# Attention with layer norm on one core: weighted values to the end of odd slots, projections to even slots, maxima transposed in mid-slot

## The diff under test

The weighted values of two tiles move from the end of even slots to the end of odd ones, and with them the work that goes behind them. The row sums get END in place of START, so that they come behind the weighted values of the same slot. The projections move to the even slots. The transposition of the maxima gets a place MID of its own, between the products for the maxima and the third score. Where a slot has one (5, 13, 21, 29), ScalarE and VectorE take the projection of the slot before at place 0. `SPREAD` moves from (18, 0) to (19, 2). `X_HIGH`, `X_LOW`, `CENTRE`, `SQUARES`, `RESCALE` and `AFFINE` stay as they are.

```diff
@@ -57,19 +57,20 @@
 
 
 LAST, CUR, NEXT = "last", "cur", "next"
-START, END = 0, 1
+
+START, MID, END = 0, 1, 2
 
 
 FILL = [
-    (1, START, "rowsum", 3, LAST), (1, END, "outproj", 0, LAST), (2, END, "outproj", 2, LAST),
-    (3, END, "outproj", 1, LAST), (5, START, "maxrow", 1, CUR), (5, END, "outproj", 3, LAST),
-    (6, END, "mean", 0, LAST), (7, END, "v", (0, 1), NEXT), (9, START, "rowsum", 0, CUR),
-    (9, END, "qk", 0, NEXT), (10, END, "var", 0, LAST), (11, END, "v", (1, 2), NEXT),
-    (13, START, "maxrow", 2, CUR), (13, END, "qk", 1, NEXT), (15, END, "qk", 2, NEXT),
-    (17, START, "rowsum", 1, CUR), (17, END, "qk", 3, NEXT), (19, END, "v", (3, 2), NEXT),
-    (21, START, "maxrow", 3, CUR), (21, END, "v", (5, 2), NEXT), (23, END, "v", (7, 1), NEXT),
-    (25, START, "rowsum", 2, CUR), (25, END, "qk", 4, NEXT), (27, END, "qk", 5, NEXT),
-    (29, START, "maxrow", 0, NEXT), (29, END, "qk", 6, NEXT), (31, END, "qk", 7, NEXT),
+    (0, END, "outproj", 0, LAST), (1, END, "rowsum", 3, LAST), (2, END, "outproj", 1, LAST),
+    (3, END, "outproj", 2, LAST), (4, END, "outproj", 3, LAST), (5, MID, "maxrow", 1, CUR),
+    (5, END, "mean", 0, LAST), (6, END, "v", (0, 1), NEXT), (8, END, "qk", 0, NEXT),
+    (9, END, "rowsum", 0, CUR), (10, END, "qk", 1, NEXT), (11, END, "var", 0, LAST), (12, END, "v", (1, 2), NEXT),
+    (13, MID, "maxrow", 2, CUR), (14, END, "qk", 2, NEXT), (16, END, "qk", 3, NEXT),
+    (17, END, "rowsum", 1, CUR), (18, END, "v", (3, 1), NEXT), (20, END, "v", (4, 2), NEXT),
+    (21, MID, "maxrow", 3, CUR), (22, END, "v", (6, 2), NEXT), (24, END, "qk", 4, NEXT),
+    (25, END, "rowsum", 2, CUR), (26, END, "qk", 5, NEXT), (28, END, "qk", 6, NEXT),
+    (29, MID, "maxrow", 0, NEXT), (30, END, "qk", 7, NEXT),
 ]
 
 FIRST = [
@@ -79,9 +80,11 @@
     (30, END, "qk", 6, NEXT), (30, END, "qk", 7, NEXT),
 ]
 
+EARLY = [slot - 1 for slot, where, _, _, _ in FILL if where == MID]
+
 X_HIGH, X_LOW = {(1, 0): (0, 1)}, {(1, 0): (0, 1)}
 CENTRE, SQUARES = {(8, 2): (0,), (9, 0): (1,)}, {(9, 0): (0,), (9, 4): (1,)}
-SPREAD = (18, 0)
+SPREAD = (19, 2)
 RESCALE, AFFINE = {(24, 2): (0,), (25, 0): (1,)}, {(25, 0): (0,), (25, 4): (1,)}
 
 SPLIT_AT = {5: 1, 7: 2, 9: 3}
@@ -446,8 +449,8 @@
         def _(act):
             def projected(turn, u):
 
-                for slot, place, kind, i, whose in turn.fill:
-                    if (slot, place) != (u, END):
+                for slot, where, kind, i, whose in turn.fill:
+                    if (slot, where) != (u, END):
                         continue
                     n = turn.filled(kind, i)
                     pair = turn.whose(whose)
@@ -475,7 +478,7 @@
             def others(turn, u, place):
                 p, last = turn.pair, turn.pair.plus(-1)
                 for slot, where, kind, i, whose in turn.fill:
-                    if kind == "maxrow" and (u, place) == (slot, 0):
+                    if kind == "maxrow" and (u, place) == (slot, 2 if where == MID else 0):
                         n = turn.filled(kind, i)
                         act.wait_ge(x_filled, n + 1)
                         if not turn.edge(-1):
@@ -484,10 +487,8 @@
                     if kind == "mean" and (u, place) == (slot + 1, 0):
                         act.wait_ge(x_filled, turn.filled(kind, i) + 1)
                         act.activation(stat_q[:, :], x_bank(turn, turn.filled(kind, i))[:, 0:QUARTER], ACT.Copy).then_inc(x_freed, 1)
-                if place == 2 and u > 0:
+                if u > 0 and place == (0 if u - 1 in EARLY and not turn.edge(-1) else 2):
                     projected(turn, u - 1)
-                elif place == 2 and LAST in turn.has:
-                    projected(turn_at(p.off - 1), SLOTS - 1)
                 if NEXT in turn.has:
                     for t in X_HIGH.get((u, place), ()):
                         act.wait_ge(x_loaded, p.plus(1).at(N_X, N_X))
@@ -548,7 +549,7 @@
                         continue
                     n = turn.filled(kind, i)
                     pair = turn.whose(whose)
-                    if kind == "qk" and place == 1:
+                    if kind == "qk" and place == (0 if slot in EARLY and not turn.edge(-1) else 1):
                         g, qk, half = i // 4, i // 2 % 2, i % 2
                         hi, lo = (parts[:, qk, k, half * HALF:(half + 1) * HALF] for k in range(2))
                         dve.wait_ge(qk_hi, pair.at(4 * GROUPS, i + 1))
@@ -574,7 +575,7 @@
             def row_sums(turn, u, place):
 
                 for slot, _, kind, i, whose in turn.fill:
-                    if kind != "rowsum" or u != slot:
+                    if kind != "rowsum" or u != slot + 1:
                         continue
                     n = turn.filled(kind, i)
                     pair = turn.whose(whose)
@@ -604,12 +605,9 @@
 
             def others(turn, u, place):
                 last, nxt = turn.pair.plus(-1), turn.pair.plus(1)
-                if u > 0:
-                    projected(turn, u, place)
-                elif LAST in turn.has:
-                    projected(turn_at(turn.pair.off - 1), SLOTS, place)
-                for slot, _, kind, i, whose in turn.fill:
-                    if kind == "maxrow" and (u, place) == (slot, 0):
+                projected(turn, u, place)
+                for slot, where, kind, i, whose in turn.fill:
+                    if kind == "maxrow" and (u, place) == (slot, 1 if where == MID else 0):
                         dve.wait_ge(max_hi_made, turn.whose(whose).at(STEPS, i + 1))
                         dve.tensor_tensor(max_lo[:, :], x_bank(turn, turn.filled(kind, i))[0:CHUNKS, 0:P],
                                           max_hi[:, :].bitcast(F32), ALU.subtract).then_inc(x_freed, 1)
@@ -802,23 +800,23 @@
                     for i in range(2):
                         for mh in range(2):
                             max_half(turn, u, i, mh)
+                    users(turn, u, MID)
                     if CUR in turn.has:
                         scores(p, u, 2)
-                    if u % 2 == 1 or CUR not in turn.has:
+                    if u % 2 == 0:
                         users(turn, u, END, 0)
                     if CUR in turn.has:
                         scores(p, u, 3)
-                    if u % 2 == 1 or CUR not in turn.has:
+                    if u % 2 == 0:
                         users(turn, u, END, 1)
-                    if u % 2 == 0:
-                        for b in (u - 2, u - 1):
-                            if u > 0 and CUR in turn.has:
+                    else:
+                        for b in (u - 3, u - 2):
+                            if b >= 0 and CUR in turn.has:
                                 weighted(p, turn.parity, b)
-                            elif u == 0 and LAST in turn.has:
+                            elif b < 0 and LAST in turn.has:
                                 weighted(p.plus(-1), 1 - turn.parity, SLOTS + b)
-                        if CUR in turn.has:
-                            users(turn, u, END, 0)
-                            users(turn, u, END, 1)
+                        users(turn, u, END, 0)
+                        users(turn, u, END, 1)
 
             turns(emit)
```

## The program it belongs to

```python
qkv = jnp.einsum('balc,adc->bald', xa, W_in) + b_in
q, k, v = jnp.split(qkv, 3, axis=-1)            # 8 heads of 32
scores = jnp.einsum('balhd,bamhd->bahlm', q * dh ** -0.5, k)
attn = jax.nn.softmax(scores, axis=-1)
o = jnp.einsum('bahlm,bamhd->balhd', attn, v).reshape(b, A, L, c)
o = jnp.einsum('balc,adc->bald', o, W_out) + b_out
y = o + xa
mu = jnp.mean(y, axis=-1, keepdims=True)
var = jnp.mean((y - mu) ** 2, axis=-1, keepdims=True)
y = (y - mu) * jax.lax.rsqrt(var + EPS) * gamma + beta
```

## Where the time went without the edit

| | |
|---|---|
| time, median of 3 runs | 4220.36 us (4220.16 to 4221.17) |
| the profiled execution | 4218.68 us, span 4216.9 us, granted clock 0.991 |
| TensorE busy | 4132.9 us (98%) |
| GpSimd busy | 3713.6 us (88%) |
| VectorE busy | 3270.1 us (78%) |
| ScalarE busy | 2696.9 us (64%) |
| TensorE waiting for the sums of GpSimd (L732) | 9.5 us, 31 times |
| TensorE waiting for exponentials (L674) | 15.1 us, 57 times |
| ScalarE idle ahead of an exponential, around a projection (six rows between 1085 and 1097 us) | 0.30 to 0.49 us |

### One profiled run, no edit

One profiled execution on the slowest core, in us unless ns is written; L12 is line 12 of the kernel. 1 busy time (PEld: TensorE's weight loads), 2 busy tenths in 40 slices (PEclk: granted clock), 3 DMA queues, 4 the chain that ended last, 5 costly groups with the idle time before them and its releaser, 6 DMA issues.

```text
span 4216.9 us, 62442 instructions
## 1 busy us (share of the span) xinstructions
PE 4132.9 (98%) x23200; PEld 2365.5 (56%) x23200; DVE 3270.1 (78%) x3333; ACT 2696.9 (64%) x4868; POOL 3713.6 (88%) x1865
## 2 busy tenths in 40 slices
PE   8999999999999999999999999999999999999996
PEld 5555555555555555555555555555555555555552
DVE  6777777877787777777777877777777778777774
ACT  4666666666666666666666666666666666666664
POOL 3998989899889989899998899898899988998986
PEclk8999999999999999999999999999999999999998
DMA  5323234333244232343332432323433324323231
GB/s 168 81 71 79 65 94 101 81 76 88 76 101 96 71 81 64 93 101 87 85 76 74 101 96 71 84 63 91 116 84 75 76 72 101 96 71 87 60 81 46
DMA packets 173198, 356.57 MB, mean 85 GB/s; under 512 B 32992, under 2 KB 72032, under 8 KB 172896
## 3 DMA queue, kind: packets, MB, share of 16 engines
q1 hardware_dynamic: 172896, 352.58, 34.2%
HBM read 77.21 MB, written 38.27 MB: 27 GB/s over the span
## 4 chain that ended last, share of the span: by engine, by line
PE 89%; DVE 6%; issue 2%; ACT 1%; POOL 0%; DMA 0%; SPq 0%; POOLq 0%; ACTq 0%; DVEq 0%
PE ps_s L674 24%; PE ps_m L689 21%; PE ps_o L702 19%; PE ps_x L767 8%; PE ps_x L748 5%; PE ps_x L778 4%; DVE row_neg L643 4%; PE ps_x L732 2%; PE ps_x L726 2%; DVE y L627 2%; PE ps_x L756 1%; PE ps_x L783 1%; ACT probs L520 1%; DVE parts L557 1%; POOL sums L441 0%
## 5 line engine op out<-in xcount | busy, mean ns | idle before, releaser
L441 POOL TENSOR_TENSOR sums<-sums,probs 128x1024 f32<-128x1024 f32 x1280 | 3009.1, 2390 | 3.1 <-ACT probs L520 0.2
L520 ACT ACTIVATE probs<-ps_s 128x512 f32<-128x512 f32 x4096 | 2284.8, 599 | 1064.7 <-PE ps_s L674 1055.6
L643 DVE TENSOR_REDUCE row_neg<-ps_m 128x1 f32<-128x1024 f32 x2048 | 2433.3, 1215 | 602.0 <-PE ps_m L689 596.1
L674 PE MATMUL ps_s<-q_stack,k_stack 98*128 98x512 f32 x4096 | 1578.4, 442 | 18.8 <-ACT probs L520 15.1
L689 PE MATMUL ps_m<-k_stack,q_stack 96*128 96x512 f32 x4096 | 1142.1, 399 | 3.0 <-DVE row_neg L643 2.8
L674 PEld LDWEIGHTS ps_s<-q_stack,k_stack 98*128 98x128 f32 x4096 | 733.9, 188 | 655.3 <-ACT probs L520 376.9
L441 POOL TENSOR_TENSOR sums<-probs 128x512 f32<-128x512 f32 x512 | 643.9, 1287 | 461.5 <-ACT probs L520 461.5
L702 PE MATMUL ps_o<-probs,v 128*32 128x512 f32 x8192 | 988.6, 600 | 0.0
L689 PEld LDWEIGHTS ps_m<-k_stack,q_stack 96*128 96x128 f32 x4096 | 764.9, 190 | 200.8 <-DVE row_neg L643 46.2
L702 PEld LDWEIGHTS ps_o<-probs,v 128*32 128x32 f32 x8192 | 214.2, 109 | 445.0 <-issue 422.3
L748 PE MATMUL ps_x<-attn,wo 128*128 128x512 f32 x500 | 253.5, 598 | 0.0
(11 more groups left out here) (102 smaller groups left out, 2058.8 us busy)
## 6 DMA issues: line engine op xcount, KB each, us to landing
q_stack<-parts SPq DMA_DIRECT2D x256, 256.0 KB, 4.1
k_stack<-parts SPq DMA_DIRECT2D x256, 256.0 KB, 4.4
scratch<-in_x SPq DMA_DIRECT2D x32, 1024.0 KB, 4.9
q_stack<-parts SPq DMA_DIRECT2D x256, 128.0 KB, 4.4
k_stack<-parts SPq DMA_DIRECT2D x256, 128.0 KB, 4.0
y<-in_x SPq DMA_DIRECT2D x32, 1024.0 KB, 5.1
scratch<-stat_q SPq DMA_DIRECT2D x256, 128.0 KB, 2.7
out_y<-y SPq DMA_DIRECT2D x32, 1024.0 KB, 4.0
```

Of the source, the lines that this page charges most:

```text
L441: pool.tensor_tensor(acc, first, probs[:, u % PRING, cols], ALU.add).then_inc(summed, 1)
L520: act.activation(probs[:, u % PRING, j * HALF:(j + 1) * HALF], ps_s[:, j % 2, :], ACT.Exp, scale=SCALE).then_inc(exp_done, 1)
L643: dve.tensor_reduce(row_neg[:, step % 2, c:c + 1], ps_m[:, c % 2, :], mybir.AxisListType.X, ALU.max, negate=True).then_inc(chunk_maxed, 1)
L674: pe.matmul(ps_s[:, j % 2, :], k_stack[0:ROWS, s // 2, j, t * P:(t + 1) * P], q_stack[0:ROWS, s // 2, s % 2, j, :], start=True, stop=True) ...
```

## A guess before measuring

TensorE was taken to bound the kernel, busy 98% of the span. Terms of 6.4 + 1.2 - 2.2 = 5.4 us a turn, times 31 turns, gave 167 us, less a little: 4375 us, range 4310 to 4420.

## On the chip

The edit cost 3.2% of the run time.

The changed kernel takes 4357.14 us (median of 5, 4356.24 to 4360.04) against 4220.5 us: 137 us slower, ratio 1.0324 with a 95% interval of 1.0310 to 1.0338. The span of the profiled execution grew from 4216.9 to 4358.2 us.

What follows compares the result with a forecast made beforehand.

Steps and rivals of the forecast that it cites:

- The main cause: Slots 1, 9 and 25: large passes lose the 3.57 us stretch without scores and delay first exponentials, 6.4 us a turn.
- the three stalls: First exponential later by about 1.5 us in slot 1, 2.0 in slot 9, 2.9 in slot 25; 6.4 us a turn.
- queues that catch up: Over the whole run: a little taken off the 167 us of added time, leaving a forecast of 4375 us.
- The smaller losses: Slots 13, 21, 29: projection copies ahead of exponentials add some 0.9 us a turn, the transposition in mid-slot 0.3.
- What went away: Waits at maxima transposition and row sums, small stalls in slots 10 and 26: 2.2 us a turn saved.
- The way to the other side: TensorE hides the delays, only removed waits of 11.7 and 9.5 us count: 4200 us; faster by over 0.2%: chance 0.05.

## Afterwards

### Why the prediction was right, and where a size was off

**The main cause.** A turn of the kernel, one for each pair of area and image, has 32 slots, one for each tile of 128 keys for four heads and half of the queries. The prediction said that passes over all of x and y, placed at the start of slots 1, 9 and 25, had run in a stretch where TensorE makes no scores (weighted values and row sums, 3.57 us), that the change moves this stretch behind those slots and leaves the passes where they were, and that each pass then delays the first exponential and with it TensorE's third score. That is the main cause. With the passes of ScalarE and VectorE cut to 16 of 1024 columns and all orders and waits kept, the changed kernel took 4187.91 us instead of 4357.14, the kernel before 4168.38 instead of 4220.5: 117 of the 137 us between the two orders go with the passes. In the trace TensorE's waits for exponentials rose from 15.1 to 129.4 us, and the slot from the first product for the maxima of slot 9 to that of slot 10 took 7.71 us where the same work took 5.63.

**The sizes of the three stalls.** Forecast were 1.5, 2.0 and 2.9 us a turn in slots 1, 9 and 25; the slots took 1.27, 2.08 and 2.33 us more than the 5.63 or 5.64 of a stretch without a pass, 5.68 together where 6.4 were forecast. The mis-sized term is the last: the rescaling on VectorE was put at 1.86 us a half, from a pair of 3.71 us. In the kernel before the first half took 2.60 us and the second 1.21 (medians); in the changed kernel both took 1.22. What made the first half long was most likely a wait for GpSimd, which ended its last addition of the step in the middle of it. Timelines of the kernel before, GpSimd and VectorE at another slot 24:

```profile
1305.05 11.75 POOL L441 TENSOR_TENSOR sums<-sums,probs 128x1024 f32<-128x1024 f32 x5
...
1315.28 3.74 DVE L627 TENSOR_TENSOR y<-y,scratch 128x1024 f32<-128x1024 f32 x2
```

GpSimd ended at 1305.05 + 11.75 = 1316.80; an undisturbed pair of 2.35 us from there ends at 1319.15, against 1315.28 + 3.74 = 1319.02 in the row. In the changed kernel the delayed passes find GpSimd idle, and the pair takes 2.35 us. The 0.64 us a turn that this half was too long are 20 us. The prediction's terms, 5.4 us a turn, add up to 4387 us, 30 more than measured; the 12 us that it took off for queues that catch up have no source in any run, and that its 4375 came nearer than its sum is luck. Of the measured stalls 0.15 us in slot 9 and 0.24 in slot 25 are turns with a lower clock of TensorE, 12 us in all, which the prediction did not have.

**The smaller losses.** The transposition in mid-slot and the projections that ScalarE now takes first were put at 1.2 us a turn. Slots 13, 21 and 29, which hold both, took 0.25, 0.28 and 0.40 us more than a plain slot, 0.93 together, and slot 19 another 0.34, which the prediction didn't have.

**What went away.** Put at 2.2 us a turn, it was 0.43 for GpSimd ahead of the row sums, 0.45 around the maxima, 0.51 behind the second square and 1.14 behind the affines, 2.53 together. The sum by these slots is 5.68 + 0.93 + 0.34 - 2.53 = 4.42; the turn grew by 4.35. With short passes 19.5 us are left between the two orders, 0.6 us a turn. They are the smaller losses (0.93 and 0.34) less the savings that do not hang on the passes (0.43 and 0.45), and 0.2 us that slot 25 keeps.

**The way to the other side** was that ScalarE and VectorE run ahead and hide the passes (4200 us). It did not come: TensorE's waits for exponentials grew by 114 us. An exponential needs the scores of its own slot, and there are two score banks for the four scores of a slot, so ScalarE cannot work far ahead.

**What the experiments did not bear out** was the repair that follows from this story. Putting all three groups of passes one slot later took the stalls away where they had been (slots 1, 9 and 25 back to 5.68, 5.64 and 5.65 us) and still made the kernel slower, 4456.71 us. Two things stood against it.

The first is GpSimd. It pauses between two steps, and most of VectorE's passes over x and y had run in that pause. With the passes over x alone one slot later (4447.01 us), x_lo took 4.39 us instead of 2.35, the transposition of the row sums behind it freed the one bank `ps_x` late, and TensorE waited 1.49 us; slot 2 grew by 1.76 us at full clock and slot 1 gave back 1.27. The Trainium skill, "SBUF — State Buffer", section "Who interferes with whom", says that VectorE and GpSimd share a pair of ports, that it is an exclusive lock, and that a VectorE instruction with two SBUF inputs contends with a GpSimd instruction that reads SBUF. The trace agrees: a pair of passes took 2.35 us beside an idle GpSimd, and 3.73 us (rescaling before, median), 4.39 us (x_lo one slot later) and 6.67 us (rescaling put in slot 22 of the kernel before) beside a busy one, and the 3.74 us pair above ends as a wait for GpSimd's end at 1316.80 would have it. The 6.67 us are more than a wait for the one addition that was under way: the pair started at 1686.58, GpSimd added back to back until 1679.41 + 11.63 = 1691.04, at 2.3 to 2.4 us an addition, and the pair ended at 1693.25, one undisturbed pair later.

The second is TensorE's clock, which fell behind the new stalls. With all passes moved, slots 2 and 10 ran at a mean granted clock of 0.76 and 0.77 in each of 30 turns. Slot 2 took 6.96 us there, and 5.33 us at full clock in the kernel with the x passes alone moved. If slot 10 lost about as much, the clock cost some 3.3 us a turn or 98 us. That is an estimate from these rows, and about what this repair lost against the changed kernel (4457 against 4357). The contention with GpSimd would then have given back about what the move had won. No run tried a schedule that keeps both the stretch without scores and the pause.

### What to carry to other kernels

When a stretch of one engine's work moves in a static schedule, list what the other engines had put under it, by their idle time ahead of the next instruction on the critical path; each pass left behind costs its length less that idle time. A pass can hang on two windows at once, here TensorE's stretch without scores and GpSimd's pause, and moving it to follow one loses the other. A long row of VectorE can be a wait for GpSimd: compare it with the same pass elsewhere before its length goes into a sum. Cutting suspected passes to a few columns in both kernels, with order and waits kept, measures their share, with what their stalls cost in clock, where moving them brings in new effects.

### What the hardware showed that was not expected

TensorE's clock fell behind short stalls. In the kernel before it stayed at full speed from 76 to 4130 us of the span. In the changed kernel slot 9 took 7.55 to 7.57 us in 27 of 30 turns and 8.99 to 9.25 in the other three; slot 25 took 7.72 to 7.74 in 25 and 9.16 to 9.19 in five. Windows of the changed kernel behind the stall of slot 9, in one of the three and in one of the 27 (us, busy time of PE, PEld, DVE, ACT and POOL, then the granted clock as a share of full speed, DMA share and GB/s):

```profile
2629.40:2631.00 1.60, 1.60 (x6) 0.49 (x9) 1.20 (x3) 1.60 (x5) 1.60 (x2) 0.50 0.00 0
...
2496.40:2498.00 1.60, 1.60 (x10) 0.50 (x14) 1.20 (x3) 1.60 (x4) 1.60 (x2) 1.00 0.00 0
```

The weighted values in those two turns, timeline of TensorE:

```profile
2628.98 1.28 PE L672 MATMUL ps_s<-q_stack,k_stack 98*128 98x512 f32 x2 [1.41 <-ACT probs L521]
2630.19 3.06 PE L700 MATMUL ps_o<-probs,v 128*32 128x512 f32 x16
...
2496.25 0.99 PE L672 MATMUL ps_s<-q_stack,k_stack 98*128 98x512 f32 x2 [1.41 <-ACT probs L521]
2497.16 1.92 PE L700 MATMUL ps_o<-probs,v 128*32 128x512 f32 x16
```

The same stall of 1.41 us was followed by 1.2 GHz in one turn (3.06 us for the weighted values) and by 2.4 GHz in another (1.92 us). Eight such turns cost about 1.5 us each, 12 of the 137 us. With x_hi and x_lo moved alone, which added a stall of 1.49 us in slot 2, slot 2 was a slow one in 13 of 30 turns (7.00 us against 5.33), slot 9 in 25 and slot 25 in 13, and the mean granted clock fell from 0.987 to 0.971. The slower turns of slots 2, 9 and 25 are 22, 35 and 12 us of the 90 by which that kernel was slower than the changed one (13 times 1.67; means of 8.89 against 7.71 us and 8.37 against 7.97, times 30). With all passes moved slots 2 and 10 were slow ones in every turn, and the mean was 0.967. What decides whether a given stall is followed by the lower clock was not tried.
